# Gathering destination rows with one whole-array product instead of four on column tiles

**Trace summary.** How to read it: one execution, slowest core, us unless ns; L and a number is a source line. 1 busy time by engine, 2 the same in 40 slices (tenths; PEclk the granted TensorE clock), 3 DMA queues, 4 the chain that set the end, 5 groups by cost and what they waited for, 6 DMA issues and landing times.

```text
span 4211.1 us, 276481 instructions
## 1 busy us (share of the span) xinstructions
PE 3625.9 (86%) x110265; PEld 3205.1 (76%) x110265; DVE 3030.5 (72%) x9318; ACT 1959.6 (47%) x3616; POOL 1086.2 (26%) x2043
## 2 busy tenths in 40 slices
PE   3777777599989999779999999759999989998997
PEld 1455455389988888669988888648888879998996
DVE  6999998778866666767876666458888875556555
ACT  1222222445544444744444444366666655555554
POOL 1111111322222222722222222442333321112111
PEclk8877778699999999889999999869999999999998
DMA  3000000377766666167776666414444439876893
GB/s 57 6 5 5 6 5 5 74 223 218 219 190 186 187 187 185 41 168 216 215 205 180 187 187 185 118 37 148 148 148 147 149 114 274 273 235 181 274 274 115
DMA packets 459373, 629.16 MB, mean 149 GB/s; under 512 B 144971, under 2 KB 301123, under 8 KB 459296
## 3 DMA queue, kind: packets, MB, share of 16 engines
q1 hardware_dynamic: 424427, 597.57, 48.4%
q0 software_dynamic: 9600, 19.68, 2.5%
q10 hardware_dynamic: 25269, 10.99, 1.0%
HBM read 512.55 MB, written 115.47 MB: 149 GB/s over the span
## 4 chain that ended last, share of the span: by engine, by line
PE 69%; DVE 13%; issue 10%; ACT 3%; SPq 2%; DMA 1%; POOL 1%; DVEq 1%; ACTq 0%; POOLq 0%
PE psum L1066 23%; PE psum L1272 14%; PE psum L1259 10%; PE psum L1070 8%; PE psum L1084 7%; PE psum L1239 3%; DVE arena L785 1%; DVE AGGf L778 1%; DMA tabf<-in_x 1%; PE psum L1471 1%; PE psum L1247 1%; DVE AGGf L783 1%; SPq L929 1%; DVE arena L1767 1%; SPq L912 1%
## 5 line engine op out<-in xcount | busy, mean ns | idle before, releaser
L1066 PE MATMUL psum<-tabf,arena 125*32 125x128 bf16 x60384 | 1419.3, 220 | 124.4 <-POOL arena L999 57.0
L1066 PEld LDWEIGHTS psum<-tabf,arena 125*32 125x32 bf16 x60384 | 1239.7, 97 | 231.4 <-issue 149.8
L1070 PE MATMUL psum<-arena 96*32 96x128 bf16 x20928 | 1256.5, 222 | 31.4 <-issue 31.3
L1104 ACT ACTIVATE arena<-psum 128x512 f32<-128x512 f32 x1300 | 780.4, 600 | 988.8 <-PE psum L1070 988.8
L1070 PEld LDWEIGHTS psum<-arena 96*32 96x32 bf16 x20928 | 722.8, 96 | 56.5 <-issue 56.5
L1272 PE MATMUL psum<-tabr,cellr 125*125 125x256 f32 x5000 | 618.5, 284 | 34.5 <-DVE tabr L1936 34.5
L1272 PEld LDWEIGHTS psum<-tabr,cellr 125*125 125x125 f32 x5000 | 601.7, 187 | 34.9 <-issue 34.9
L999 POOL COPY arena<-tabf 96x512 bf16<-96x512 bf16 x402 | 268.9, 669 | 1234.5 <-PE psum L1070 1176.3
L1121 DVE TENSOR_SCALAR arena<-arena,row 125x512 bf16<-125x512 bf16 x956 | 334.2, 350 | 334.2 <-PE psum L1070 280.2
L1084 PE MATMUL psum<-arena 128*32 128x129 f32 x10400 | 563.1, 278 | 1.6 <-issue 1.6
L1259 PE MATMUL psum<-tabf,arena 125*125 125x384 bf16 x2500 | 511.9, 327 | 0.0
(11 more groups left out here) (241 smaller groups left out, 5187.3 us busy)
## 6 DMA issues: line engine op xcount, KB each, us to landing
arena<-cells_kept SPq DMA_DIRECT2D x500, 315.0 KB
arena<-slots_turned SPq DMA_DIRECT2D x302, 384.0 KB
cells_kept<-arena SPq DMA_DIRECT2D x625, 126.0 KB
arena<-slots_turned SPq DMA_DIRECT2D x252, 288.0 KB
tabf<-slots_turned SPq DMA_DIRECT2D x100, 384.0 KB
arena<-slots_turned SPq DMA_DIRECT2D x50, 512.0 KB
tabf<-slots_turned SPq DMA_DIRECT2D x50, 512.0 KB
tabf<-rows_stacked SPq DMA_DIRECT2D x200, 96.0 KB
```

Source lines behind the costliest of these rows:

```text
L1066: pe.matmul(psCell[b][q:q + GW, g * D:(g + 1) * D], fr, rows, start=g == 0 and p == 0, stop=False, tile_position=(0, q), skip_group_check= ...
L1070: m = pe.matmul(psCell[b][q:q + GW, g * D:(g + 1) * D], toB[:, b, g * CELL + q:g * CELL + q + GW], cur[:, part_of(at), g, :], start=g == 0 ...
L1104: act.activation(msgs[:, SLOT[pos], :, 0:D], psCell[SLOT[pos]].rearrange("p (c d) -> p c d", d=D), ACT.Relu).then_inc(f_msg, 1)
```

**Timings so far.**

- Time, median of 3: 4207.72 us
- The profiled execution: its time, its span: 4212.92 us, 4211.1 us
- TensorE busy, share of the span: 86%
- VectorE, ScalarE, GpSimd busy: 72%, 47%, 26%
- Products of source rows, L1066: 60,384, mean 220 ns, busy 1419.3 us
- Products of destination rows, L1070: 20,928, mean 222 ns, busy 1256.5 us
- Products of `scatter`, L1084 (instructions): 10,400, busy 563.1 us
- L1066, L1070 and L1084 in the chain that ended last: 23%, 8% and 7% of the span
- Granted TensorE clock, mean: 0.927

**Reference program.**

```python
h = x @ W_enc.T + b_enc
row, col = (edge_index[0], edge_index[1])
for l in range(n_layers):                      # 2 layers
    m = jnp.concatenate([h[row], h[col]], axis=-1)
    m = jax.nn.relu(m @ msg_W1[l].T + msg_b1[l])
    m = m @ msg_W2[l].T + msg_b2[l]
    agg = jax.ops.segment_sum(m, col, num_segments=h.shape[0])
    upd = jnp.concatenate([h, agg], axis=-1) @ upd_W[l].T + upd_b[l]
    h = _layer_norm(h + upd, ln_g[l], ln_b[l])
```

**Modification.** For the groups of four source tiles that are all real (12 of the 13), the destination rows of group g are added by one product with all 128 columns of `toB` and the whole PSUM bank height, with no `tile_position`. It accumulates onto what the column-tiled products left, and the next group's column-tiled products follow it. The group that holds the spare tile (k = 12) keeps the four products.

```diff
@@ -1065,6 +1065,10 @@
                                     continue
                                 pe.matmul(psCell[b][q:q + GW, g * D:(g + 1) * D], fr, rows, start=g == 0 and p == 0, stop=False,
                                           tile_position=(0, q), skip_group_check=True)
+                        if 4 * k + RG <= NT:
+                            m = pe.matmul(psCell[b][:, g * D:(g + 1) * D], toB[:, b, g * CELL:(g + 1) * CELL], cur[:, part_of(at), g, :],
+                                          start=False, stop=True, skip_group_check=True)
+                            continue
                         for j in range(RG):
                             q = j * GW
                             m = pe.matmul(psCell[b][q:q + GW, g * D:(g + 1) * D], toB[:, b, g * CELL + q:g * CELL + q + GW], cur[:, part_of(at), g, :],
```

**Estimate beforehand.** The prediction took TensorE to bound the message parts and added 290 us for first-pass visits and 217 us for second-pass ones, about 500 us, to 4208 us: about 4700 us, range 4180 to 5650 us.

**After the run.** Slower: a run takes 35.7% more time than it did.

The changed kernel takes 5708.04 us (median of 8 runs, 5704.79 to 5711.3) beside 4207.52 us of the kernel before: 1.3566 times as long, with a 95% interval of 1.3551 to 1.3581. That is 1500 us more.

What follows compares the result with a forecast made beforehand.

Steps and rivals of the forecast that it cites:

- TensorE bounds the message parts: Message parts: TensorE busy 198.84 of 200 us in the first pass, idle 25 of 300 us in the second.
- The exchange itself is worth nothing: Destination products of a visit, 16 replaced by 4: fewer instructions, same array time, 0.06 us a set against 0.058 us.
- A change costs between nothing and 0.17 us, likely 0.06: Eight changes a visit between narrow tiles and whole array: 0.48 us a first-pass visit, 0.36 us a second-pass one.
- The second pass has 0.12 us of slack a visit: Second pass: 1.37 us a visit, TensorE idle about 0.12 us of it, cutting the added cost to 0.36 us.
- The clock stays where it was: Both passes: not stated in the prediction, whose sum has no term for the clock.
- The range of 4180 to 5650 us: Whole kernel: range around 4700 us; chance of slower by over 0.2% 0.75, within 0.2% 0.11.
- the prediction's own upper bound: Each change waits until earlier products are through: 0.17 to 0.18 us exposed, 1.4 us a visit, about 1,650 us.
- The way to a faster kernel, by fewer instructions: Changes cost nothing, instruction count holds the stream: perhaps 5 ns saved 4,832 times, near 4185 us; chance of faster 0.14.

**Why the prediction was wrong.**

The main cause of the 1500 us is the eight changes that each changed visit makes between four column tiles and the whole array, and the lower clock that the stream of them keeps. (A visit fills one PSUM bank: 48 narrow products of source rows, the products of destination rows, and the `scatter` of an earlier visit.) Each change costs 0.11 us of TensorE, which bounds these parts. With the four whole-array products moved to the end of the visit, so that two changes are left of eight, the kernel took 4373.67 us in place of 5708.04, and with six left 4812.27 us. A visit takes 1.13 us with no change, 1.35 with two, 1.79 with six and 2.02 with eight, all at full clock. With one visit in six of the first passes put back to narrow products the clock there went from 0.50 to 1.00 and the kernel took 4983.23 us.

In shares: in the first passes a visit goes from 1.19 to 2.02 us by the changes, 604 x 0.83 = 501 us. In the second passes it goes from 1.37 to 1.91 us in the mean (157 visits in 300 us), 700 x 0.54 = 378 us. And about 600 visits more than before run at half clock, at 3.10 us (1002.25 to 1005.35) in place of 2.02, another 650 us. The sum is about 1530 us beside 1500 measured.

Two steps of the prediction failed, the clock, which it left out, and the price of a change, which it put at half of what it is. Point by point:

- **TensorE bounds the message parts.** Right: ScalarE, VectorE and GpSimd did the same work in both kernels (1,960, 3,031 and 1,086 us busy before, 1,960, 3,101 and 1,081 after) and waited longer for TensorE.
- **The exchange itself is worth nothing, four narrow products at a time costing as much as one whole one.** Right. In the kernel with two changes a visit the four whole-array products took 0.32 us together, which leaves 0.058 us for one that follows another, beside 0.06 us for a set of four narrow ones.
- **A change costs between nothing and 0.17 us, likely 0.06.** The place was right and the size was off: it is 0.11 us, nearly twice the price that the sum used and about midway between it and the upper bound. The 0.06, a third of that bound, was a guess with no row behind it. The prediction added 0.48 us to a visit of the first passes and 0.36 to one of the second, 604 visits each; with 0.11 us the same sum gives (0.88 + 0.76) x 604 = 991 us, about 5200 us.
- **The second pass has 0.12 us of slack a visit.** Too small. Its visits need about 1.13 us from start to start and took 1.37 us, so 0.24 us were free, and the first pass had 0.06 us. Busy time hid them, since each product counts as busy for 0.23 us while it holds the array for a quarter as much or less. Six of the seven visits of a tile change: 0.89 x 6 / 7 = 0.76 us were added and 0.54 us seen, so 0.22 us went into that slack.
- **The clock stays where it was.** This is the step that carried the time out of the range, and it was never stated: the sum took every price from stretches at 1.00, with no term for a lower clock. The first passes ran at 0.50 instead, which cost about 650 us; without it the kernel would by this have taken about 5060 us. Both kernels start these passes at 0.50. In layer 0 the one before was at full clock by about 860 us of the span, the changed one not until its first undisturbed visit, some 930 us later.
- **The range of 4180 to 5650 us.** Its upper end lay below the prediction's own upper bound: 1,650 us on top of 4208 are about 5860 us. That the measured 5708 us lies below that sum is no support for the bound, as 650 us of it come from the clock and not from dearer changes.
- **The way to a faster kernel, by fewer instructions.** It did not show. Even with two changes a visit and 14,496 products fewer the kernel is 4% slower than before, 169 us, or 0.16 us a visit in the first passes and about 0.1 in the second.

The Trainium skill, "TensorEngine Tiling (Array Packing)", Key Properties, says that a change of mode drains TensorE. The traces agree that a price is paid, and in both directions: 0.15 us from the start of the last product to the start of the next across a change. That is less than the 0.23 us that a product takes to its modelled end, so the wait is not for that end. What the 0.11 us consists of, the array running empty or the weights that can't be loaded ahead, these runs don't tell apart.

The Trainium skill, "TensorE: Matmul & The Clock Gate", Part 1, says that the low clock is the default and that activity lifts it. The trace agrees in part: 0.50 at the start of each first pass in both kernels, lifted in the kernel before, and kept in the changed kernel until a visit without changes came. But the profile's busy time of TensorE read 10.00 of 10 us at 0.50 just before the rise and at 0.93 in the stretch of it, so it doesn't show which clock to expect. The kernels with two, six and eight changes in a changed visit have the same products in it, and only the last kept the low clock, so their order decides here; why it does, the runs don't show.

**What to carry to other kernels.**

Price a product on TensorE by the distance between starts, and count the changes between column tiles and the whole array: one costs 0.11 us here, as much as eight narrow products side by side at 0.014 us each. If both kinds are needed, put all the products of one kind together, as in the kernel with two changes a visit, and where the narrow form costs no more array time, as here, stay with it. A change that puts short waits into a dense TensorE stream may also cost it its full clock, as it did here, so look at the granted clock by stretch before and after, and price the change at both levels.

**What the runs showed of the hardware.**

- A change between four 128 x 32 column tiles and the whole array costs about 0.11 us in either direction (0.11 to 0.12 to the whole array, 0.10 back). It is nearly the same at 2.4 GHz (0.215 us for two) and at 1.2 GHz (0.23 us for two), although the products themselves take twice as long at 1.2 GHz.
- TensorE can stay at 1.2 GHz for over 900 us while its busy time by the profile is 100%. With eight changes in every visit it stayed there; with six in every visit, or eight in five visits of six, it did not. In the second passes of the changed kernel six visits with eight changes each, 12 us in all, follow one another between two undisturbed ones, and the clock stays at 1.00. Whether a longer stream of them that starts at 1.00 would keep it wasn't tried.
- The lines' busy times mislead here in both directions: L1070 was busy for 1256.5 us before and held the array for 4 x 0.06 of the 1.13 us of a visit, about a fifth, and the whole-array line is busy for 1251.6 us after with less than a quarter of the products.
